# Set-up of a fused MoE, attention, MoE kernel: order of the first groups' statistics, splits, clears and gates

## What was changed

On DVE, both first groups' statistics come first, then the weight split, and the bias split at the start of step -1 (before: statistics of group 0, xt_lo, both splits, then the statistics of group 1). On GpSimd, rstd and shift of group 1 follow at once on those of group 0, and zero_row is cleared ahead of everything but the constants. The third q buffer is written by ACT, which copies zero_row over it after its step -2, and no longer by GpSimd after step -1. On ACT, in steps with s < 0, the exp of the gates comes behind xn and not ahead of it.

```diff
--- before.py
+++ after.py
@@ -220,16 +220,21 @@
             nc.gpsimd.tensor_tensor(upper[:, q % 2], pair[:, q % 2, 0], pair[:, q % 2, 1],
                                     ALU.add).then_inc(upper_done, 1)
 
+        def rstd_of(n, b):
+            pool.wait_ge(eps_done, n)
+            nc.gpsimd.tensor_tensor(rstd[:, b], var_eps[:, b], c["minus_half"][:, 0:Q],
+                                    ALU.pow).then_inc(rstd_done, 1)
+            pool.wait_ge(rstd_done, n)
+            nc.gpsimd.tensor_tensor(shift[:, b], neg_mean[:, b], rstd[:, b], ALU.mult).then_inc(shift_done, 1)
+
         def part(i, s, q):
             N, B, b, n = s + 2 < G, 0 <= s, s % 2, i + 3
             if B:
                 add_upper(i, q)
-            if q == 0 and N:
-                pool.wait_ge(eps_done, n)
-                nc.gpsimd.tensor_tensor(rstd[:, b], var_eps[:, b], c["minus_half"][:, 0:Q],
-                                        ALU.pow).then_inc(rstd_done, 1)
-                pool.wait_ge(rstd_done, n)
-                nc.gpsimd.tensor_tensor(shift[:, b], neg_mean[:, b], rstd[:, b], ALU.mult).then_inc(shift_done, 1)
+            if q == 0 and N and not (x_dram is not None and s == -1):
+                rstd_of(n, b)
+            if q == 0 and x_dram is not None and s == -2:
+                rstd_of(2, 1)
         return part
 
     def scalar(act):
@@ -241,6 +246,10 @@
                 last = nc.scalar.activation(scaled[:, q % 2, j], y_high[q % 2][:, j * D:(j + 1) * D], ACT.Copy,
                                             scale=gates[:, s % 2, q, 4 + j:5 + j])
             last.then_inc(high_used, 1)
+
+        def exp_gap(i):
+            act.wait_ge(chain, (i + 1) * CH + 2)
+            nc.scalar.activation(egap[:, :], gap[:, :], ACT.Exp).then_inc(egap_ready, 1)
 
         def part(i, s, q):
             b, n = s % 2, i + 3
@@ -253,15 +262,16 @@
                 nc.scalar.activation(xt_hi[:, b], xt_bank[:, :], ACT.Copy).then_inc(hi_ready, 1)
             if B:
                 experts(i, s, q)
-            if q == 1 and A:
-                act.wait_ge(chain, (i + 1) * CH + 2)
-                nc.scalar.activation(egap[:, :], gap[:, :], ACT.Exp).then_inc(egap_ready, 1)
+            if q == 1 and A and s >= 0:
+                exp_gap(i)
             if q == 1 and N:
                 act.wait_ge(shift_done, n)
                 for k in range(Q):
                     last = nc.scalar.activation(xn[:, k], x_all[:, bass.ds((i + 2) * Q + k, 1), :].rearrange("p a d -> p (a d)"),
                                                 ACT.Identity, scale=rstd[:, b, k:k + 1], bias=shift[:, b, k:k + 1])
                 last.then_inc(xn_done, 1)
+            if q == 1 and A and s < 0:
+                exp_gap(i)
         return part
 
     def vector(dve):
@@ -290,13 +300,33 @@
 
             dve.wait_ge(chain, (n - 1) * CH + k)
 
+        def first_groups():
+
+            for g in range(2):
+                dve.wait_ge(x_in, (g + 1) * 16)
+                for k in range(Q):
+                    last = nc.vector.bn_stats(stats[:, k], tile(g * Q + k))
+                last.then_inc(stat_done, 1)
+                dve.wait_ge(stat_done, g + 1)
+                for k in range(Q):
+                    last = nc.vector.bn_aggr(moments[:, g, k], stats[:, k])
+                last.then_inc(mom_done, 1)
+                dve.wait_ge(mom_done, g + 1)
+                nc.vector.tensor_scalar(neg_mean[:, g], moments[:, g, :, 0], -1.0, None, ALU.mult)
+                nc.vector.tensor_scalar(var_eps[:, g], moments[:, g, :, 1], EPS, None, ALU.add).then_inc(eps_done, 1)
+
         def part(i, s, q):
             N, A, B = s + 2 < G, -1 <= s and s + 1 < G, 0 <= s
             a, b, m, n = (s + 1) % 2, s % 2, i + 3, i + 2
             flat = gates[:, a].rearrange("p q e -> p (q e)")
-
-
-            if q == 0 and N:
+            early = x_dram is not None and s < 0
+
+            if early and s == -2 and q == 0:
+                first_groups()
+                made["split_low"](dve)
+            if early and s == -1 and q == 0:
+                made["split_bias"](dve)
+            if q == 0 and N and not early:
                 if x_dram is not None:
                     dve.wait_ge(x_in, m * 16)
                 else:
@@ -518,7 +548,7 @@
     max_t_ready, max_copied = sem("max_t_ready"), sem("max_copied")
     max_in = [sem("max_in0"), sem("max_in1")]
     wt_ready, wt_exp, wt_causal, av_done = sem("wt_ready"), sem("wt_exp"), sem("wt_causal"), sem("av_done")
-    later_set = sem("later_set")
+    later_set, zero_set = sem("later_set"), sem("zero_set")
     out_copied, turned_ready = sem("out_copied"), sem("turned_ready")
     recip_done, attn_done = sem("recip_done"), sem("attn_done")
     attn_t_ready, attn_t_copied = sem("attn_t_ready"), sem("attn_t_copied")
@@ -580,6 +610,15 @@
 
         nc.gpsimd.memset(q_rows[b][:, :, :].bitcast(U32), 0).then_inc(zeroed, 1)
 
+    def zero_rows(act, b):
+
+        act.wait_ge(zero_set, 1)
+        nc.scalar.activation(q_rows[b][:, :, :], zero_row[0:KD, :].unsqueeze(1).broadcast_to([KD, H, N]),
+                             ACT.Copy).then_inc(zeroed, 1)
+
+    def set_up_zero(pool):
+        nc.gpsimd.memset(zero_row[:, :], 0.0).then_inc(zero_set, 1)
+
     def set_up_columns(pool):
 
         for b in range(3):
@@ -590,7 +629,6 @@
     def set_up_masks(pool):
         nc.gpsimd.memset(ones_r[:, :].bitcast(FP32), 1.0).then_inc(zeroed, 1)
         nc.gpsimd.memset(ones_row[:, :], 1.0)
-        nc.gpsimd.memset(zero_row[:, :], 0.0)
         nc.gpsimd.memset(ident16[:, :], 0.0)
         nc.gpsimd.memset(later_q[:, :, :], 0.0).then_inc(later_set, 1)
         nc.gpsimd.memset(later_k[:, :, :], 1.0).then_inc(later_set, 1)
@@ -932,7 +970,8 @@
                 last.then_inc(proj_ready, 1)
         return part
 
-    return dict(constant_rows=constant_rows, sync=sync, set_up_rows=set_up_rows, set_up_columns=set_up_columns, set_up_masks=set_up_masks,
+    return dict(constant_rows=constant_rows, sync=sync, set_up_rows=set_up_rows, zero_rows=zero_rows, set_up_zero=set_up_zero,
+                set_up_columns=set_up_columns, set_up_masks=set_up_masks,
                 order_columns=order_columns, gpsimd=gpsimd, scalar=scalar, vector=vector, tensor=tensor,
                 x_done=proj_added, attn_done=attn_done, wt_exp=wt_exp)
 
@@ -984,6 +1023,7 @@
         def _(pool):
             made["make"](pool)
 
+            attention["set_up_zero"](pool)
             attention["set_up_rows"](pool, 0)
 
             def after(i):
@@ -991,7 +1031,6 @@
                     attention["set_up_rows"](pool, 1)
                     attention["set_up_columns"](pool)
                 if i == -1:
-                    attention["set_up_rows"](pool, 2)
                     attention["set_up_masks"](pool)
             run_layers(pool, moe1["gpsimd"](pool), attention["gpsimd"](pool), moe2["gpsimd"](pool), G, B, after)
 
@@ -1000,17 +1039,15 @@
             made["split_high"](act)
 
             def after(i):
+                if i == -2:
+                    attention["zero_rows"](act, 2)
                 if i == -1:
                     attention["order_columns"](act)
             run_layers(act, moe1["scalar"](act), attention["scalar"](act), moe2["scalar"](act), G, B, after)
 
         @block.vector
         def _(dve):
-            def after(i):
-                if i == -2:
-                    made["split_low"](dve)
-                    made["split_bias"](dve)
-            run_layers(dve, moe1["vector"](dve), attention["vector"](dve), moe2["vector"](dve), G, B, after)
+            run_layers(dve, moe1["vector"](dve), attention["vector"](dve), moe2["vector"](dve), G, B)
 
         @block.tensor
         def _(pe):
```

## What the kernel has to compute

```python
x = x + 0.5 * ffn(layernorm(x), Wg, We, be)
x = x + attn(layernorm(x), Wq, Wk, Wv, Wo, Wf)
x = x + 0.5 * ffn(layernorm(x), Wg, We, be)

def ffn(x):                       # 8 experts, 128 x 128 each, best two of them
    probs = softmax(x @ Wg)
    top_vals, top_idx = top_k(probs, 2)
    gates = top_vals / sum(top_vals)
    expert_out = einsum("th,ehd->etd", x, We) + be[:, None, :]
    return sum(gates[..., None] * expert_out[top_idx, tok, :], axis=1)

def attn(x):                      # 16 heads of 8, causal, with a forget gate
    q, k, v = x @ Wq, x @ Wk, x @ Wv
    c = cumsum(log_sigmoid(x @ Wf))
    scores = q @ k.T * scale + c[i] - c[j]        # j <= i, else -1e30
    return (softmax(scores) @ v) @ Wo
```

## The kernel as it stood

| | before |
|---|---|
| median of 3 runs | 492.1 us (491.86 to 494.57) |
| the profiled execution: its time, its span | 494.02 us, 492.3 us |
| PE busy | 424.1 us (86%) |
| DVE busy | 370.6 us (75%) |
| ACT busy | 274.4 us (56%) |
| POOL busy | 242.5 us (49%) |
| busy of 10 us, 34 to 44 us after the start | PE 8.56, DVE 9.96, ACT 6.78, POOL 6.10 |

### One profiled run, no edit

The page is one execution under the profiler, slowest core; times in us unless marked ns, Lnnn a source line. Parts: engine busy times, 40 slices in busy tenths (PEclk is TensorE's granted clock), DMA queues, the critical chain, the costliest instruction groups (busy, mean ns, idle before and its releaser), DMA issues.

```text
span 492.3 us, 12103 instructions
## 1 busy us (share of the span) xinstructions
PE 424.1 (86%) x3488; PEld 309.6 (63%) x3488; DVE 370.6 (75%) x1316; ACT 274.4 (56%) x757; POOL 242.5 (49%) x398
## 2 busy tenths in 40 slices
PE   0688888766899999999999999999999989888884
PEld 0566666535676766766676676676667657666662
DVE  2999999975657866865775686676667637999996
ACT  3366676440255664565565456455555765766753
POOL 9775556352135434533534543553443443566554
PEclk9999999885689999999999999999999989999999
DMA  3211000023342333233233233323322000000101
GB/s 108 89 52 20 1 0 1 1 91 110 87 117 75 109 101 103 84 97 116 69 99 105 76 100 99 100 85 98 115 75 72 3 3 0 23 24 21 43 22 43
DMA packets 29402, 32.47 MB, mean 66 GB/s; under 512 B 2312, under 2 KB 26140, under 8 KB 29370
## 3 DMA queue, kind: packets, MB, share of 16 engines
q1 hardware_dynamic: 28282, 31.57, 22.1%
q10 hardware_dynamic: 1088, 0.52, 0.4%
HBM read 16.05 MB, written 15.20 MB: 63 GB/s over the span
## 4 chain that ended last, share of the span: by engine, by line
PE 42%; DVE 20%; DMA 18%; issue 10%; ACT 4%; POOL 3%; DVEq 1%; SPq 1%; ACTq 0%; POOLq 0%
DMA a_q_rows<-a_max_t 14%; PE bank L809 10%; PE bank L824 8%; DVE m_lower L278 6%; PE bank L839 6%; PE bank L812 5%; DVE m_stats L305 2%; PE bank L930 2%; PE bank L925 2%; PE bank L922 2%; DMA q_stage<-a_q_parts 2%; POOL m_pair L216 2%; DVE x_all L287 2%; PE bank L848 1%; DVE m_best_no L346 1%
## 5 line engine op out<-in xcount | busy, mean ns | idle before, releaser
L735 DVE TENSOR_REDUCE a_neg_max<-bank 128x2 f32<-128x512 f32 (+1 forms) x192 | 124.5, 686 | 77.9 <-PE bank L812 77.5
L674 ACT ACTIVATE a_weights<-bank 128x512 f32<-128x512 f32 x192 | 108.2, 591 | 60.7 <-PE bank L824 56.0
L620 POOL TENSOR_SCALAR_AFFINE_SELECT a_weights<-a_weights 128x512 f32<-128x512 f32 (+1 forms) x96 | 75.7, 789 | 127.7 <-ACT a_weights L674 127.7
L809 PE MATMUL bank<-a_k_rows,a_q_rows 104*128 104x256 f32 (+1 forms) x512 | 103.2, 327 | 5.8 <-DMA a_k_rows<-k_stage 4.9
L809 PEld LDWEIGHTS bank<-a_k_rows,a_q_rows 104*128 104x128 f32 x512 | 81.3, 203 | 25.3 <-issue 18.2
L241 ACT ACTIVATE m_scaled<-bank,m_gates 128x128 f32<-128x128 f32 x256 | 72.5, 366 | 26.8 <-PE bank L387 26.8
L824 PE MATMUL bank<-a_q_rows,a_k_rows 106*128 106x512 f32 (+1 forms) x192 | 70.7, 447 | 11.9 <-DMA a_q_rows<-a_max_t 9.8
L216 POOL TENSOR_TENSOR m_pair<-m_scaled 128x256 f32<-128x256 f32 x64 | 48.5, 758 | 62.4 <-ACT m_scaled L241 62.3
L278 DVE SCALAR_TENSOR_TENSOR m_lower<-bank,m_gates,m_lower 128x128 f32<-128x128 f32 x192 | 65.5, 341 | 1.2
L812 PE MATMUL bank<-a_mask,a_ident 128*128 128x256 bf16 (+1 forms) x192 | 64.3, 335 | 0.0
L839 PE MATMUL bank<-a_weights,a_v 128*32 128x128 f32 x1536 | 62.1, 280 | 0.0
(11 more groups left out here) (121 smaller groups left out, 785.5 us busy)
## 6 DMA issues: line engine op xcount, KB each, us to landing
a_k_rows<-k_stage SPq DMA_DIRECT2D x16, 416.0 KB
k_stage<-a_k_parts SPq DMA_DIRECT2D x48, 128.0 KB
q_stage<-a_q_parts SPq DMA_DIRECT2D x48, 128.0 KB
a_q_rows<-q_stage SPq DMA_DIRECT2D x64, 96.0 KB
x_all<-in_L_attn_x SPq DMA_DIRECT2D x8, 256.0 KB, 2.7
out_x<-x_all SPq DMA_DIRECT2D x8, 256.0 KB, 2.3
we<-in_L_ffn_We SPq DMA_DIRECT2D x1, 512.0 KB, 3.9
k_stage<-a_c_parts SPq DMA_DIRECT2D x32, 16.0 KB
```

The source lines that it names most:

```text
L620: nc.gpsimd.affine_select(out=diagonal, in_=diagonal, compare_op=ALU.is_ge, fill=0.0, base=0, pattern=[[0, heads.stop - heads.start], [1, P]],
L674: nc.scalar.activation(weights[n // 2 % 3][:, half:half + 4, :].rearrange("p h n -> p (h n)"), wt_bank[n % 2][:, :], ACT.Exp).then_inc(wt_ ...
L735: nc.vector.tensor_reduce(neg_max[:, t, first:first + heads], score_bank[p % 2][:, :].rearrange("p (h n) -> p h n", h=heads), AX.X, ALU.ma ...
L809: nc.tensor.matmul(bank[:, n * keys:(n + 1) * keys], q_rows[b][0:KR, h, t * P:(t + 1) * P], k_rows[b][0:KR, h % NU, 0:keys], start=n == 0, ...
```

## A guess before measuring

Bound: the first-25-us chain of second-group statistics, ACT xn and PE transposes. ACT free at 10.8 plus 3.3 to 4.2 clearing put transposes 1.9 to 2.6 us sooner; 2.1 us total gain gave 490.0 us, range 488.5 to 492.6.

## Measured

Faster: a run takes 1.2% less time than it did.

The changed kernel took 487.38 us (median of 19 runs, 483.49 to 493.18), the kernel before 493.52 us beside it (19 runs, 490.54 to 496.11). The ratio is 0.9877, with a 95% interval of 0.9852 to 0.9901: 1.2% faster, 6.1 us between the medians. The forecast had been 2.1 us.

A forecast was written before the change was run, and what follows sets the result against it.

The forecast's parts named there:

- the change acts only in the first 25 us: Whole kernel: the effect is confined to the first 25 us; after that DVE, almost always busy, passes on any head start.
- The xn of the second group: ACT's normalisation of the second group, first 25 us: starts from 14.1 to 15.0 on instead of 16.88, for 1.65 us.
- the transposes: PE's transposes of the second group: at about 16.0 to 16.7 instead of 18.58, 1.9 to 2.6 us sooner.
- The 16.0: Early end of the time range, 16.0 to 16.7, forecast for PE's transposes of the second group.
- The clear of the third q buffer on ACT: ACT's clearing of 4096 elements ahead of the second xn: estimated 3.3 us by slope, 4.2 by plain scaling.
- The sum: Total gain: 2.1 us less, with PE's second-group transposes put 1.9 to 2.6 us sooner.
- The denom: DVE operation after the gates' exp: 3.61 us beside the third memset, median 0.16; short POOL work keeps the gates ready in time.
- The bias split: DVE's split in the set-up: waits for the second memset, ends near the logits, costs about 0.1 us at most.
- the second memset: GpSimd's memset in the set-up: runs at about 10 to 13.4, and the bias split waits for it.

## Looking back

### Why the prediction was wrong

**Where it failed: "the change acts only in the first 25 us".** The changed kernel took 487.38 us against 493.52, 6.1 us less; the forecast was 2.1 us less. On ACT the exp of the gates was moved behind xn, the normalisation, in every step with s < 0 (the steps that fill the pipeline), in a function that both MoE layers use. At the start of the second one, ACT works for attention and for MoE in turn. There it had idled 1.62 us for the gap of the gates and then done xn for 1.63 us ahead of the exp of the attention weights, for which PE waited 1.70 us (0.16 after the change). With only this edit in the second MoE layer, on the otherwise unchanged kernel, the time was 489.08 us against 492.32 (ratio 0.9929, 0.9898 to 0.9959), by the ratio 3.5 us less. With only this edit taken back from the changed kernel, the median was again 489.08 us (0.9945, 0.9913 to 0.9977), so the set-up is worth 2.7 us by the ratio. This second place is the cause of the miss, and by these values the larger part of the gain; the two intervals overlap, so which part is larger is not certain.

**About half of that second gain went with the clock.** Between the two traces, ACT's order brought 1.5 us (the head start grew from 3.8 to 5.3 us where the weights' exp stands), and the matmuls behind it another 1.5 us: with the exp first, PE idled 1.70 us, and its granted clock then fell to the 1.2 GHz level for part of the stretch (mean 0.83 of full over 10 us before, 0.66 with the exp put back in that layer), with xn first it held 2.4 GHz (1.00). The four profiles with the edit all show 1.00 there, and all four gained 3.0 us on the trace before in this place. That the idle time brings the fall is read from this agreement of six traces; no run isolates it.

**The set-up itself: right in mechanism, near in size.** The xn of the second group was put at 14.1 to 15.0 and started at 14.15; the transposes at 16.0 to 16.7, and they started at 15.85, 2.73 us sooner than the 18.58 of before. The 16.0 was a slip of the sum: an xn at 14.1 and the 1.70 us from xn to the transposes in the trace before (16.88 to 18.58) give 15.8. The clear of the third q buffer on ACT was put at 3.3 to 4.2 us and took 3.61, and the GpSimd memset beside it kept its 3.51. The sum took 2.1 us from the middle of the range; the head start that DVE's loop carried on was 2.6 us, and the kernel with only the set-up part gained 2.7. The order on ACT is needed for it: with all of the change but the exp ahead of xn in the first MoE layer, the time was 489.56 us (0.9927), no better than the second-layer edit alone. It is not enough by itself, as far as the trace before tells: xn started there at 16.88, right behind the shift that ended at 16.84, so the earlier statistics are needed too; no run tests the order without them.

**The denom: right.** The denom, DVE's small operation between the gates' exp and the gates, was said to shrink from 3.61 us once no long memset ran beside it, and it took 0.58 us. With the third clear back on GpSimd it took 3.15 us, ending with the memset, and PE idled 4.17 us for the gates.

**The bias split: right in mechanism, too small in size.** It was to wait for the second memset, put at 10 to 13.4, and cost at most 0.1 us. The memset ran from 10.52 to 14.03, and the cast took 3.52 us (11.46 to 14.98). It ended 0.27 us after the next memset on GpSimd (0.74 us from 13.97), as it had ended 0.27 us after a short one in the trace before (12.77, 13.04), which fits a cast held by two in a row. The maxima of the logits started at 15.73, though the last logit matmul ended at 14.38. That 1.35 us cost next to nothing in this trace, since PE was as late on its own path: it began the last of its first six expert matmuls, 0.43 us apart, at 18.89, the split gates were there at 19.30, and PE's transpose of them started at 19.36. But DVE was busy without a break from the cast to there, and the chain of waits runs through it.

**Both waits look like one mechanism.** In these traces DVE's cast and its denom (a TENSOR_SCALAR), each with one float32 input in SBUF, do not end before a GpSimd memset that began before or with them, be the operation 4 or 512 values wide, while two-input subtractions, statistics and the reciprocal of the denom run on. From the kernel before:

```profile
12.03 0.74 POOL L586 MEMSET a_v<- 128x768 f32 x1
...
12.33 0.71 DVE L125 CAST bias_split<-bias 96x512 fp32r<-96x512 f32 x1
...
16.71 3.61 DVE L336 TENSOR_SCALAR m_denom<-m_egap 128x4 f32<-128x4 f32 x1
16.79 3.51 POOL L581 MEMSET a_q_rows<- 109x4096 uint32 x1
...
20.23 0.97 POOL L591 MEMSET a_ones_r<- 2x1024 f32 x1
...
20.35 0.18 DVE L350 RECIPROCAL m_g<-m_denom 128x4 f32<-128x4 f32 x1
```

The denom and the memset start within 0.08 us of each other there, and the rows do not tell which came first; the reciprocal takes 0.18 us in the middle of a memset. The Trainium skill, "SBUF — State Buffer", section "SBUF: two separate sides", says that DVE operations in a 2-port mode and GpSimd share one pair of ports under an exclusive lock; the Trainium skill, "VectorE: DVE Perf Modes", section "Mode 2×_2P — use both read ports for one tensor", names tensor_scalar and tensor_copy (the cast here) on SBUF as what runs in such a mode. The traces agree: 3.61 and 3.15 us for a denom beside a memset of 3.51, and 0.58 beside one of 0.94.

**What the forecast could not have had.** The head start grew by some 1.2 us during attention in this pair of traces. The kernel with only the second MoE layer's edit, which acts some 240 us later, showed the same clock there (mean 0.87 over 64 us, against 0.76 in the trace before) and was 2.0 us ahead at 156 us. And the kernel with only the set-up part, which is the same as the changed one up to the second MoE layer, won 3.0 us in attention and not 1.2. So such a step comes without the set-up change and varies between executions; why the clock there differs stays open.

### What to carry to other kernels

List every place that a changed condition reaches before costing any of them: in a function shared by several layers, the stage with the idle engine and a consumer waiting behind it may be another one than the change is named for. Where an engine waits in program order for a late input, put work whose inputs are there in that wait. In this kernel a long memset on GpSimd held up DVE's cast and denom, and not its subtractions, statistics and reciprocal; so lay it beside such work, or give it to ACT in a gap, if nothing behind it on ACT is late.

### What was not expected of the hardware

The lock works the other way too: GpSimd's rstd of group 1 (four values, 1.02 us for group 0) took 2.00 us beside DVE's subtraction of 1024 values with two SBUF inputs, which ran from 8.21 to 9.43. The Trainium skill, "SBUF — State Buffer", section "SBUF: two separate sides", counts DVE operations with two SBUF inputs as holders of the shared pair against a GpSimd operation that reads SBUF; the 2.00 us agrees with it, and it did not hold up xn, for which ACT itself was late. It did push the long memset behind it on GpSimd back, by about 1 us (an estimate: 2.00 less 1.02), and with it the end of DVE's cast.
